# The last steps of a pipelined decoder layer written out on each engine, with part of the last group's sparsemax rows moved from ScalarE to VectorE

### What is the reference?

```python
attn = sparsemax(scores)                                   # clip(x - tau, 0), sums to one
x = x + cross_attention(layernorm(x), ctx, ctx)
x = x + causal_self_attention(layernorm(x))                # softmax(q k / 4) v, then W_proj
w, top1 = max(softmax(router)), argmax(softmax(router))
x = x + w * (layernorm(x) @ expert_w[top1] + expert_b[top1])
```

### What does the change do?

The loop of equal steps ends with step 15. Two steps of their own (TAIL) and an end are written out for each engine, in an order of their own, and the orders of the uses of the two shared banks follow them. For the last groups the gathers and spreads by DMA are replaced: ScalarE copies each half, multiplied by a mask of zeros and ones, to its place, and TensorE adds both masked halves in the projection, with four matmuls in place of two. This holds for the cross attention's output from group 13 on, for the attended values from group 12 on, and for the queries from group 14 on. The attended values of groups 14 and 15 go to a bank of their own. Rows 8 to 15 of the last group's 16 rows get their excesses and weights on VectorE. The experts' bias is added last, or later than before, for the last groups.

```diff
-STEPS = range(-1, NG + 5)
+STEPS = range(-1, NG)
+TAIL = range(NG, NG + 2)
+END = NG - 1
+MASKED_OUT, MASKED_ATTENDED, MASKED_QUERIES, FREE_ATTEND = NG - 3, NG - 4, NG - 2, NG - 2
...
+def bias_after(g):
+    return 2 if g < NG - 5 else 3 if g == END else 4
...
+                for k in TAIL:
+                    if k - 3 < MASKED_QUERIES:
+                        spread_queries(k - 3)
+                    spread_last(k - 2)
+                    store(k - 5)
+                for g in (END - 2, END - 1, END):
+                    store(g)
...
                 def project_out(g):
-                    pe.wait_ge(o2_in, (g + 1) * (16 * P // DH))
+                    if g < MASKED_ATTENDED:
+                        pe.wait_ge(o2_in, (g + 1) * (16 * P // DH))
+                    elif g < FREE_ATTEND:
+                        act_kept("attend", g)
+                    else:
+                        pe.wait_ge(attend_kept, g - FREE_ATTEND + 1)
...
+                        for c in range(NC):
+                            for j in range(2):
+                                nc.tensor.matmul(dve_ps[:, 0:D], attended_half(c, j), w_proj[:, c, :], start=(c == 0 and j == 0),
+                                                      stop=(c == NC - 1 and j == 1))
...
+                for k in TAIL:
+                    old, first, second, third = k - 2, k - 3, k - 4, k - 5
+                    project(first)
+                    route(third)
+                    experts(third, 0)
+                    turn(old, 1, 0)
+                    turn(old, 1, 1)
+                    turn_probs(second)
+                    output(old, 0)
+                    turn_first(first)
...
+                    gate_biases(third)
+                    experts(third, 3)
+                    self_scores(first)
+                    turn_second(second)
+                project(END)
+                route(END - 2)
+                experts(END - 2, 0)
+                turn_probs(END - 1)
+                turn_first(END)
+                experts(END - 2, 1)
+                attend(END - 1)
+                project_queries(END)
+                experts(END - 2, 2)
+                project_out(END - 1)
+                project_values(END)
+                experts(END - 2, 3)
+                self_scores(END)
+                turn_gates(END - 2)
+                turn_second(END - 1)
+                gate_biases(END - 2)
+                route(END - 1)
+                experts(END - 1, 0)
+                turn_probs(END)
+                experts(END - 1, 1)
+                attend(END)
+                experts(END - 1, 2)
+                project_out(END)
+                turn_gates(END - 1)
+                gate_biases(END - 1)
+                experts(END - 1, 3)
...
+                turn_second(END)
+                route(END)
+                experts(END, 0)
+                experts(END, 1)
+                turn_gates(END)
+                experts(END, 2)
+                gate_biases(END)
+                experts(END, 3)
...
+                        for m in range(NC):
+                            for j in range(T):
+                                nc.scalar.activation(bd2[:, m, :, j * LQ:(j + 1) * LQ],
+                                                     act_ps[:, m * P:(m + 1) * P].rearrange("p (b q) -> p b q", b=G), ACT.Identity,
+                                                     bias=b_qm[:, m, j:j + 1], scale=q_scale[:, j:j + 1])
...
+                def last_excess(*rows):
+                    for r in rows:
+                        last_rows.settle(JUNK - 1)
+                        last_rows.post(v.scalar_tensor_tensor(
+                            junk_v[:, r % JUNK, :], s_sb[:, END % 3, r // T, r % T, 0:LK], neg4[:, END % 2, r:r + 1],
+                            zero[:, 0:1].to_broadcast([P, LK]), ALU.add, ALU.max, accum_out=f4[:, 0, r:r + 1]))
+                def last_weights(*rows):
+                    for r in rows:
+                        row = s_sb[:, END % 3, r // T, r % T, 0:LK]
...
+                        v.scalar_tensor_tensor(row, row, neg5[:, END % 2, r:r + 1], zero[:, 0:1].to_broadcast([P, LK]), ALU.add, ALU.max,
+                                               accum_out=weight_sum[:, END % 2, r:r + 1]).then_inc(dve_weights_made, 1)
...
                 def add_biases(g):
                     if there(g):
                         dve_bank("bias", g)
-                        dve.wait_ge(e_emptied, g * 4 + 2)
+                        dve.wait_ge(e_emptied, g * 4 + bias_after(g))
```

More of the change, by code:

```diff
@@ L311, in build @@
         attention_and_experts(nc, a, x_sb, ident, quad_mask, flag, out)
-STEPS = range(-1, NG + 5)
+STEPS = range(-1, NG)
+TAIL = range(NG, NG + 2)
+END = NG - 1
 FREE_BANKS = NG - 6
+MASKED_OUT, MASKED_ATTENDED, MASKED_QUERIES, FREE_ATTEND = NG - 3, NG - 4, NG - 2, NG - 2
+EARLY_KEYS, EARLY_VALUES = 2, 5
 def there(g):
     return 0 <= g < NG
[L322 to L330, removed]
@@ L333, with uses_of_bank @@
[L333 to L336, removed]
+def uses_of_bank(steady, tail, end):
+    uses = []
+    for steps, pieces in ((STEPS, steady), (TAIL, tail)):
+        for k in steps:
+            uses += [(name, k - behind) for name, behind in pieces if there(k - behind)]
+    return uses + list(end)
@@ new lines @@
+ACT_ORDER = uses_of_bank(
+    (("last", 2), ("gates", 5), ("probs", 4), ("attend", 4), ("turn_first", 3), ("qk", 3), ("values", 3), ("turn_second", 4), ("scores", 3)),
+    (("probs", 4), ("turn_first", 3), ("qk", 3), ("attend", 4), ("values", 3), ("last", 2), ("gates", 5), ("scores", 3), ("turn_second", 4)),
+    (("probs", END - 1), ("turn_first", END), ("qk", END), ("values", END), ("scores", END), ("gates", END - 2), ("turn_second", END - 1),
+     ("probs", END), ("gates", END - 1), ("turn_second", END), ("gates", END)))
@@ new lines @@
+DVE_ORDER = uses_of_bank(
+    (("route", 5), ("y", 3), ("bias", 5), ("proj", 4), ("scores", 3)), (("y", 3), ("route", 5), ("proj", 4), ("bias", 5), ("scores", 3)),
+    (("y", END), ("route", END - 2), ("proj", END - 1), ("scores", END), ("bias", END - 2), ("route", END - 1), ("proj", END),
+     ("bias", END - 1), ("route", END), ("bias", END)))
+ACT_USES = {use: n for n, use in enumerate(use for use in ACT_ORDER if use[0] != "scores")}
+ACT_BEFORE_SCORES = {use[1]: n - use[1] for n, use in enumerate(ACT_ORDER) if use[0] == "scores"}
@@ L339, in expert_bank @@
+ACT_AFTER_SCORES = {ACT_ORDER[n + 1]: use[1] for n, use in enumerate(ACT_ORDER) if use[0] == "scores"}
+DVE_USES = {use: n for n, use in enumerate(DVE_ORDER)}
+def bias_after(g):
+    return 2 if g < NG - 5 else 3 if g == END else 4
 def expert_bank(g, p):
@@ L434, in fused_layer, with weighed @@
         e_made, e_emptied = sem("e_made"), sem("e_emptied")
+        masks_made, attend_made, attend_kept = sem("masks_made"), sem("attend_made"), sem("attend_kept")
+        dve_excess_made, dve_weights_made = sem("dve_excess_made"), sem("dve_weights_made")
+        def weighed(engine, g, b):
+            if g == END and b >= 2:
+                engine.wait_ge(dve_weights_made, (b - 1) * T)
+            else:
+                engine.wait_ge(weights_made, g * G + b + 1)
         ok_made, least_made, flag_turned, flag_made = sem("ok_made"), sem("least_made"), sem("flag_turned"), sem("flag_made")
@@ L488, in store @@
                     sp.wait_ge(e_emptied, g * 4 + 4)
+                    if bias_after(g) == 4:
+                        sp.wait_ge(dve_bank_emptied, DVE_USES["bias", g] + 1)
                     sp.dma_start(out[:, g, :], acc[:, g % 2, :]).then_inc(stored[g % 2], 16)
@@ L586, in _ @@
                             copy_last(k - 1, b)
+                for k in TAIL:
+                    check_sums(k - 2)
+                    root_of_first(k - 3)
+                    if there(k - 1):
+                        refine(k - 1)
+                    root_of_second(k - 4)
+                    if there(k - 1):
+                        for b in range(G):
+                            copy_last(k - 1, b)
+                root_of_first(END)
+                root_of_second(END - 1)
+                root_of_second(END)
             @block.tensor
@@ L592, in act_room @@
                         pe.wait_ge(act_bank_emptied, ACT_USES[name, g])
+                    if (name, g) in ACT_AFTER_SCORES:
+                        pe.wait_ge(dve_bank_emptied, DVE_USES["scores", ACT_AFTER_SCORES[name, g]] + 1)
                 def act_kept(name, g):
@@ L690, in project @@
                 def project(g):
-                    pe.wait_ge(o_in, (g + 1) * (16 * P // DH))
+                    if g < MASKED_OUT:
+                        pe.wait_ge(o_in, (g + 1) * (16 * P // DH))
+                    else:
+                        pe.wait_ge(o_copied, g * G + G)
                     pe.wait_ge(al_in, (g + 1) * (16 * G * NC))
                     dve_room("y", g)
-                    for c in range(NC):
```

(242 more changed lines are left out.)

77 lines of the change are left out of this document (54 added, 23 removed).

### Where does the old version spend its time?

The page is one execution under the profiler, slowest core; times in us unless marked ns, Lnnn a source line. Parts: engine busy times, 40 slices in busy tenths (PEclk is TensorE's granted clock), DMA queues, the critical chain, the costliest instruction groups (busy, mean ns, idle before and its releaser), DMA issues.

```text
span 856.8 us, 22119 instructions
## 1 busy us (share of the span) xinstructions
PE 730.9 (85%) x7267; PEld 522.7 (61%) x7267; DVE 680.4 (79%) x2999; ACT 587.8 (69%) x1983; POOL 101.8 (12%) x365
## 2 busy tenths in 40 slices
PE   3978767888899999999999999999998777777673
PEld 1556545567767676767676767676766555555431
DVE  5439999989799999999999999999999972433231
ACT  2444879889888888888888888888888578321100
POOL 1000000101102020211111111111111111101000
PEclk9999988989999999999999999999999989988576
DMA  6305210202021212111111212121101010010000
GB/s 252 101 24 186 83 57 2 63 8 69 15 64 18 67 29 55 40 45 48 37 57 27 63 21 66 18 68 16 19 10 20 9 20 18 17 20 7 13 12 11
DMA packets 84269, 37.98 MB, mean 44 GB/s; under 512 B 77673, under 2 KB 80114, under 8 KB 81970
## 3 DMA queue, kind: packets, MB, share of 16 engines
q1 hardware_dynamic: 82704, 35.28, 15.9%
q10 hardware_dynamic: 1442, 1.19, 0.4%
HBM read 25.55 MB, written 4.46 MB: 35 GB/s over the span
## 4 chain that ended last, share of the span: by engine, by line
PE 53%; DVE 23%; ACT 7%; SPq 5%; issue 4%; DMA 2%; POOL 0%; POOLq 0%; DVEq 0%; ACTq 0%
DVE junk_v L1133 11%; PE quad_ps L611 8%; PE expert_ps L807 7%; PE quad_ps L625 7%; PE quad_ps L671 5%; PE z_ps L738 3%; PE z_ps L715 3%; SPq L484 3%; PE o_ps L684 2%; PE quad_ps L648 2%; PE z_ps L759 2%; ACT s_sb L931 2%; PE quad_ps L807 2%; PE z_ps L695 2%; PE z_ps L697 2%
## 5 line engine op out<-in xcount | busy, mean ns | idle before, releaser
L1133 DVE SCALAR_TENSOR_TENSOR junk_v<-s_sb,tau 128x257 bf16<-128x257 f32 x512 | 221.5, 480 | 1.1
L931 ACT ACTIVATE s_sb<-s_sb,neg 128x257 f32<-128x257 f32 x256 | 133.4, 536 | 5.0 <-POOL neg L523 4.7
L923 ACT ACTIVATE junk_a<-s_sb,neg 128x257 bf16<-128x257 f32 x256 | 128.4, 504 | 5.4 <-DVE neg L1167 5.4
L611 PE MATMUL quad_ps<-ctx_sb,wk 128*128 128x257 f32 x448 | 112.7, 396 | 6.8 <-ACT s_sb L894 6.8
L1087 DVE MAX8 top<-s_sb 128x8 f32<-128x257 f32 x256 | 96.2, 412 | 21.2 <-ACT s_sb L894 21.2
L1133 DVE SCALAR_TENSOR_TENSOR junk_v<-s_sb,low 128x257 bf16<-128x257 f32 x256 | 109.6, 482 | 0.6
L807 PE MATMUL expert_ps<-f_w_exp,f_xt 128*128 128x512 f32 x192 | 97.8, 633 | 0.5 <-ACT f_xt L975 0.5
L611 PEld LDWEIGHTS quad_ps<-ctx_sb,wk 128*128 128x128 f32 x448 | 85.5, 201 | 19.4 <-ACT s_sb L894 6.9
L625 PE MATMUL quad_ps<-wv,ctx_sb 128*128 128x256 f32 x352 | 87.7, 392 | 0.6 <-ACT a_t L902 0.6
L902 ACT ACTIVATE a_t<-quad_ps 128x512 f32<-128x512 f32 x128 | 69.6, 602 | 22.4 <-PE quad_ps L671 22.2
L671 PE MATMUL quad_ps<-ident,s_sb 128*128 128x128 f32 x512 | 71.5, 286 | 13.0 <-issue 6.2
(11 more groups left out here) (177 smaller groups left out, 1298.0 us busy)
## 6 DMA issues: line engine op xcount, KB each, us to landing
ctx_sb<-in_ctx_t SPq DMA_DIRECT2D x16, 1028.0 KB, 5.2
x_sb<-in_x SPq DMA_DIRECT2D x4, 512.0 KB, 5.7
queries<-q_t SPq DMA_DIRECT2D x4, 512.0 KB, 3.1
q_bd<-queries SPq DMA_DIRECT2D x128, 16.0 KB, 1.9
f_w_exp<-in_w_exp SPq DMA_DIRECT2D x1, 2048.0 KB
al_wide<-al_t SPq DMA_DIRECT2D x128, 1.0 KB
o_t<-o_sb SPq DMA_DIRECT2D x128, 16.0 KB, 2.6
f_bd<-f_q SPq DMA_DIRECT2D x128, 16.0 KB, 1.9
```

What stands on the lines that cost most here:

```text
L611: mm = nc.tensor.matmul(key_bank(g, m)[:, 0:LK], wk[:, c, m * P:(m + 1) * P], ctx_sb[:, g % 2, b, c, :], start=(c == 0), stop=(c == NC - 1))
L923: nc.scalar.activation(junk_a[:, r % JUNK, :], s_sb[:, g % 3, r // T, r % T, 0:LK], ACT.Relu, bias=neg4[:, g % 2, r:r + 1], accum_out=f4[: ...
L931: ins = nc.scalar.activation(row, row, ACT.Relu, bias=neg5[:, g % 2, r:r + 1], accum_out=weight_sum[:, g % 2, r:r + 1])
L1133: newton.post(v.scalar_tensor_tensor(junk_v[:, r % JUNK, :], row, t[:, 0, r:r + 1], row, ALU.is_gt, ALU.mult, accum_out=total[:, 0, r:r + 1]))
```

### How long did it take before?

| what | value |
|---|---|
| median of three runs | 860.61 us (857.64 to 861.76) |
| profiled execution, its own time | 858.59 us |
| its span | 856.8 us |
| TensorE busy | 730.9 us, 85% of the span |
| VectorE busy | 680.4 us, 79% |
| ScalarE busy | 587.8 us, 69% |
| mean granted TensorE clock | 0.945 of full speed |

### Faster or slower?

The edit saved 2.4% of the run time.

The changed kernel takes 838.59 us, median of four runs (837.2 to 840.64), beside 859.18 us of the kernel before in the same comparison. The ratio is 0.9759, with a 95% interval of 0.9723 to 0.9795: 20.6 us faster. The profiled execution took 839.34 us, its span is 837.6 us, and the mean granted clock rose from 0.945 to 0.958.

A forecast was written before the change was run, and what follows sets the result against it. In the last 149 us it took no engine as the bound, but a chain through DMA issue and back; without DMA, TensorE. Steps 16 and 17 (77 to 64 us) and the end (72 to 57) save 28 us: 832 us, range 818 to 846.

The forecast's parts named there:

- DMA issue and landing were to leave the chain: In the chain's 177 us window, gathers and query spreads take 27.5% or 49 us; masked ScalarE copies replace all but one spread.
- Moved rows were to save at least 8 us of ScalarE: Last group's excesses and weights: 16 rows leave ScalarE for VectorE, about 0.5 us each, at least 8 us.
- Steps 16 and 17 were to shrink from 77 to 64 us: The two steps up to the last group's projection at 772 us, which took 77 us, were put at 64.
- the wait of the self scores for the bias sum: In the new order, self scores wait for the last bias sum; named as a reason not all time comes back.
- its unlikely case: VectorE's in-order rows and bias sums stall every step 5 us, TensorE at half clock: about 866 us; slower had chance 0.03.
- The end was to shrink from 72 to 57 us: Group 15's dependent chain, from its projection to the last sum, falls from 72 to 57 us with other groups' experts between.
- A denser order was to hold the clock higher: TensorE's clock, 0.50 in the stretch with the last experts, should be held higher by a denser order; no separate size.
- 0.75 us a matmul as the price at half clock: In the stretch with the last experts, at clock 0.50, a matmul took about 0.75 us.
- A doubled projection was to cost about 1.1 us of TensorE: Each projection that adds both masked halves costs about 1.1 us more of TensorE.
- The extra copies for the queries: Masked copies for a group's queries add some 2 us.

### Why was the prediction right in its direction and within its range, and where it missed?

The main cause of the outcome: the masked copies on ScalarE take the DMA round trips off the chain in the last steps, in an order that was written for them. With the written-out order alone, all DMA moves put back and all rows on ScalarE, the kernel took 1.0253 of the time before. Masked copies and moved rows together turn that loss of 21.7 us into the gain of 20.6 us. With the gathers of the last two groups' attended values and the last spread of queries put back alone, the kernel took 0.9979 of the time before; with the DMA moves of steps 16 and 17 put back alone, 1.0004. Either undoes the gain. No run has the masked copies in the order of the kernel before, so what they are worth there stays open.

The forecast was 832 us (818 to 846) and the time is 838.59. Below, steps 16 and 17 are the stretch from VectorE's last sum of step 15 to the start of the last group's projection, and the end is the stretch from there to the last sum. The forecast had 13 us saved in steps 16 and 17 and 15 in the end; the profiles show 1.7 and 18.3. That the time still lies in the range owes something to luck: the end gave more than was forecast, where the steps gave almost nothing.

- **DMA issue and landing were to leave the chain: right.** They were 49 us of the chain in the window before, and no gather is on it after. Where the gathers of the last two groups are put back, issuing and landing of one of them are 6.7 us of chain again: issues of about 0.6 us each, one behind the other, and 2.0 us from the last issue to the landing. The Trainium skill (DMA: Bandwidth & Descriptors, Issuing engines are not separate DMA queues) says that the time to issue a DMA is usually small beside the DMA itself. The trace differs for a set of eight small ones issued in a row: one issue is 0.6 us, and seven of them are 4.7 us ahead of the 2.0 us of the last. The measurement decides.
- **Moved rows were to save at least 8 us of ScalarE: right.** With all rows back on ScalarE alone its busy time rose from 589.4 to 598.0 us, and the kernel was 10.2 us slower than the change, uncertain by 5; the profile shows 5.2 us of it in steps 16 and 17.
- **Steps 16 and 17 were to shrink from 77 to 64 us: this step failed.** They took 74.6 us, counted from VectorE's last sum of step 15, where the kernel before took 76.3. The prediction named the wait of the self scores for the bias sum, but its 64 us had no term for it; a loss of 5 us a step stood only in its unlikely case. The wait was real: TensorE stood 2.4 and 2.1 us for it in the two steps, the scores behind the first took 3.5 us in place of 2.0, and the projection at the head of the next step 5.1 us in place of 2.6 both times. With the bias added ahead of the second normalisation and the last two expert terms these steps took 63.9 us in the profile, at a clock of 0.97 in place of 0.87, and by the timed ratios the kernel was 6.3 us faster than the change, uncertain by 5. The prediction also gave the written-out order no price; without the masked copies and the moved rows it lost 23 us in these steps.
- **The end was to shrink from 72 to 57 us: right in kind, the gain under-sized.** It took 53.6 us. With its gathers (and the last spread of queries) back alone it took 67.3: in stretches cut to whole microseconds, TensorE waited 9.5 us for the two gathers and was busy 4.5 us more, at a clock of 0.80 in place of 0.89. So in these two profiles about two thirds of the loss is waiting and one third the lower clock.
- **A denser order was to hold the clock higher: right for the end.** There it was 0.89 in place of 0.72, and the four expert passes of the last group took 1.7 to 1.9 us, where three of them took 3.2 to 3.7 before. The prediction read 0.75 us a matmul as the price at half clock, but that is a mean over a longer window with both clocks; those three passes of four matmuls give 0.8 to 0.9 each. The kernel before, with idle matmuls in the waits of its last steps, was 5.6 us faster (2 to 9 by the interval). In steps 16 and 17 it was wrong: 0.87 in place of 0.91. The Trainium skill (TensorE: Matmul & The Clock Gate, What's actually happening) says that TensorE is throttled by default and that activity releases the throttle; the run with idle matmuls agrees, 3.2 and 3.7 us a pass falling to 2.0.
- **A doubled projection was to cost about 1.1 us of TensorE: between what it cost at the two clocks.** The output's projection over both masked halves took 1.7 us at full clock, where the undoubled one took 1.1, and 3.4 us at half clock, where the undoubled one took 1.9: 0.6 and 1.5 us more. At the head of steps 16 and 17 and of the end the changed kernel paid about the higher price, 3.1 to 3.4 us each time. The extra copies for the queries were sized well: 2.9 us in place of 0.6.

It was not settled which waits of the written-out order cost its 22 us; the trace of the kernel with that order alone shows 14.2 us of TensorE waiting for the output's gather and a clock of 0.74 in steps 16 and 17.

### What carries over to other kernels?

An order written for masked copies is not neutral: measure the order and the copies apart, since here the order alone lost 22 us and the copies with the moved rows brought 42. Where TensorE is in order and half clock is a risk, ask of each short wait at a step's boundary how many matmuls stand right behind it: taking away two waits of some 2 us was worth about 6 us by the timed runs, uncertain by 5. A sum in a shared PSUM bank should be drained as soon as it is there, and not behind other work of the same engine: here it stood behind a normalisation and two more terms of the same accumulator.

### What did the runs show of the hardware?

The same short wait can end at either clock. In step 16 of the changed kernel TensorE waited 2.04 us ahead of the turn of the last weights, and the projection of the attended values right behind it took 3.16 us. With the bias added ahead of the second normalisation, an edit that acts only later in the step, the matmuls before that place have the same order and, but for the first two groups of the step, the same lengths; the wait is 2.03 us, and the projection took 1.99 us. So the order of the work alone does not decide the clock after such a wait; that this is behind the spread of that kernel's runs (825.5 to 832.8 us) is a guess.

Idle matmuls, whose results nobody reads, made the kernel before faster when put into the waits of its last steps: 0.9935 of its time, with TensorE busy 47.4 us of the 59 us end at a clock of 0.95, as its stretch shows:

```profile
773.00:832.00 59.00, 47.38 (x289) 25.15 (x287) 22.34 (x61) 8.67 (x25) 4.50 (x18) 0.95 0.06 12
```

Before, with fewer matmuls, it was busy 52.5 us of 72 at 0.72.
